# ScalarE takes both turned banks of each unit's last step, VectorE one of the other turned step; the slot table is laid out anew

## What was changed

ScalarE's `probs_low` copies, in step 3 of a unit, the second turned bank as well as the first; VectorE's `probs_high` returns at once in that step and copies only in step 1. The numbers of LAG are new. Within a unit of the heads, the order of the operations on TensorE and on GpSimd comes out as it was. On ScalarE `cat_small` now stands behind the exponentials of the slot in which `cat` runs, where it stood ahead of them; on VectorE `keep_low` (once in four units) runs about one slot earlier.

```diff
 LAG = {
-    "left": 1.8, "scores": 4.2, "turn": 7.8, "times_values": 12.65, "add_h2": 14.75,
-    "head_out": 13.7, "rows": 12.15,
-
-    "high_0": 8.95, "left_high": 2.55, "exps": 6.15, "probs_low": 8.3, "u_high": 13.25,
-    "cat_small": 13.65, "keep_high": 16.3, "rows_sb": 11.8,
-
-    "low_0": 9.0, "rows_low": 11.9, "left_low": 2.95, "recip": 6.75, "scale_max": 4.9, "probs_high": 8.7, "u_low": 13.45,
-    "cat": 14.3, "keep_low": 18.7, "take_out": 14.15, "leaky": 15.9,
-
-    "columns": 2.3, "send": 11.5,
-
-    "halves_2": 8.1, "double": 0.05, "values": 4.9, "negate": 5.4, "norm": 7.25, "add_x": 19.45,
+    "left": 1.55, "scores": 3.9, "turn": 7.55, "times_values": 12.25, "add_h2": 14.4,
+    "head_out": 13.2, "rows": 11.5,
+
+    "high_0": 9.0, "left_high": 3.1, "exps": 6.25, "probs_low": 9.05, "u_high": 13.45,
+    "cat_small": 14.5, "keep_high": 16.5, "rows_sb": 12.05,
+
+    "low_0": 9.35, "rows_low": 12.5, "left_low": 3.55, "recip": 6.7, "scale_max": 4.85, "probs_high": 8.6, "u_low": 13.45,
+    "cat": 14.0, "keep_low": 17.3, "take_out": 14.25, "leaky": 18.05,
+
+    "columns": 0.35, "send": 8.4,
+
+    "halves_2": 7.8, "double": 0.15, "values": 4.7, "negate": 5.65, "norm": 7.2, "add_x": 19.15,
 }
...
                 act.activation(probs(u, i, 0), turned(0), ACT.Copy).then_inc(S["p_low"], 1)
+                if i == NB - 1:
+                    act.activation(probs(u, i, 1), turned(1), ACT.Copy).then_inc(S["p_high"], 1)
...
             def probs_high(at, l):
                 u, i = l // NB, l % NB
-                if i in SENT:
+                if i in SENT or i == NB - 1:
                     return
```

## The program it belongs to

```python
def gat_layer(x, graph, W, b):
    h = x @ W
    s = jnp.einsum('bnd,bmd->bnm', h, h) * graph
    s = jnp.where(s == 0.0, NEG_INF, s)
    a = jax.nn.softmax(s, axis=2)
    return jnp.einsum('bnm,bmd->bnd', a, h) + b
# B, N, C_IN, HID, HEADS, C_OUT = (16, 512, 64, 128, 8, 64)
heads = jax.vmap(lambda W, b: gat_layer(flow_x, graph, W, b))(Wh, bh)
x = jax.nn.leaky_relu(cat, negative_slope=0.01)     # cat: heads side by side
out = gat_layer(x, graph, W_out, b_out)
...
x = _layernorm(x + _L1_gnn_ref(x, adj, ...), axis=-1)
```

## The kernel as it stood

| | before |
|---|---|
| median of 3 runs | 1194.95 us (1193.62 to 1195.28) |
| profiled execution, its own time | 1193.24 us |
| its span | 1191.4 us |
| TensorE busy | 1058.0 us (89%) |
| VectorE busy | 933.9 us (78%) |
| GpSimd busy | 885.9 us (74%) |
| ScalarE busy | 811.3 us (68%) |
| L579 exponentials on ScalarE, 128x512 | 576 of mean 714 ns, each with a read of the sum of mean 191 ns |
| L464 normalizing on GpSimd, 128x512 | 576 of mean 726 ns |
| L803 copy on VectorE, PSUM to SBUF, 128x512 | 144 of mean 681 ns |
| L608 small branch of the activation on ScalarE, 128x512 | 128 of mean 683 ns |

### Profiler output for the unedited kernel

One profiled execution on the slowest core, in us unless ns is written; L12 is line 12 of the kernel. 1 busy time (PEld: TensorE's weight loads), 2 busy tenths in 40 slices (PEclk: granted clock), 3 DMA queues, 4 the chain that ended last, 5 costly groups with the idle time before them and its releaser, 6 DMA issues.

```text
span 1191.4 us, 30733 instructions
## 1 busy us (share of the span) xinstructions
PE 1058.0 (89%) x10360; PEld 581.1 (49%) x10360; DVE 933.9 (78%) x2205; ACT 811.3 (68%) x1810; POOL 885.9 (74%) x1251
## 2 busy tenths in 40 slices
PE   6996899998999899898899989989999988789994
PEld 5552444454444454454454544544445555576471
DVE  6156788987888888788888889878888888474757
ACT  4343688887888788787877878878888877332131
POOL 2034888888888888788888888888888888633525
PEclk9998899999999999999999999999999999899997
DMA  6000434446335444334434443453354533100003
GB/s 146 1 1 15 100 82 92 97 81 104 85 81 98 90 96 92 81 80 104 85 80 101 78 99 90 87 100 82 87 99 75 90 81 81 36 1 1 1 1 70
DMA packets 343620, 87.87 MB, mean 74 GB/s; under 512 B 341968, under 2 KB 342992, under 8 KB 343504
## 3 DMA queue, kind: packets, MB, share of 16 engines
q1 hardware_dynamic: 343504, 86.16, 35.7%
HBM read 4.33 MB, written 2.10 MB: 5 GB/s over the span
## 4 chain that ended last, share of the span: by engine, by line
PE 32%; POOL 18%; DVE 17%; issue 17%; ACT 14%; DMA 1%; DVEq 0%; POOLq 0%; ACTq 0%; SPq 0%
POOL arena L464 9%; ACT arena L579 8%; PE PS L1071 6%; PE PS L951 5%; PE PS L1036 5%; DVE arena L784 4%; PE PS L932 4%; PE PS L1080 4%; PE PS L1026 3%; PE PS L1053 3%; DVE arena L803 2%; ACT arena L601 2%; POOL arena L477 2%; POOL negm L458 2%; PE PS L1102 2%
## 5 line engine op out<-in xcount | busy, mean ns | idle before, releaser
L464 POOL TENSOR_SCALAR arena<-arena,rinv 128x512 f32<-128x512 f32 x576 | 418.1, 726 | 88.0 <-DVE rinv L795 46.3
L579 ACT ACTIVATE arena<-arena,negm 128x512 f32<-128x512 f32 x576 | 409.4, 714 | 61.9 <-POOL negm L458 59.0
L784 DVE CUSTOM_DVE_ANT_0 arena<-PS,ADJX 128x512 f32<-128x512 f32 x576 | 370.7, 681 | 4.3 <-PE PS L1036 3.2
L1036 PE MATMUL PS<-arena 64*128 64x512 f16 x1728 | 238.2, 380 | 0.0
L1026 PE MATMUL PS<-MASK,IM 64*128 64x512 bf16 x1152 | 176.1, 382 | 38.5 <-DVE mx L784 28.5
L477 POOL TENSOR_TENSOR arena<-arena 128x512 f16<-128x512 f32 x144 | 163.7, 1157 | 9.4
L1071 PE MATMUL PS<-arena 128*64 128x256 f32 x1152 | 149.5, 404 | 11.7 <-issue 7.4
L1036 PEld LDWEIGHTS PS<-arena 64*128 64x128 f16 x1728 | 89.4, 95 | 99.8 <-issue 3.6
L608 ACT ACTIVATE arena<-PS,bhS 128x512 f32<-128x512 f32 x128 | 80.9, 683 | 75.1 <-PE PS L1092 75.1
L458 POOL TENSOR_TENSOR negm<-zero,mx 128x2 f32<-128x2 f32 x288 | 101.5, 352 | 33.7 <-DVE mx L784 10.8
L1053 PEld LDWEIGHTS PS<-ident,arena 64*128 64x128 f32 x2304 | 83.9, 138 | 83.8 <-issue 83.8
(11 more groups left out here) (129 smaller groups left out, 1520.0 us busy)
## 6 DMA issues: line engine op xcount, KB each, us to landing
arena<-arena SPq DMA_TRANSPOSE x320, 2.7
X<-in_x_dram SPq DMA_DIRECT2D x8, 256.0 KB, 5.0
out_dram<-X SPq DMA_DIRECT2D x3, 512.0 KB, 3.8
arena<-in_adj_dram SPq DMA_DIRECT2D x1, 1024.0 KB, 5.6
arena<-in_L_gnn_Wh_dram SPq DMA_DIRECT2D x2, 256.0 KB, 3.7
out_dram<-X SPq DMA_DIRECT2D x2, 256.0 KB, 2.6
arena<-in_L_gnn_W_out_dram SPq DMA_DIRECT2D x1, 256.0 KB, 3.6
arena<-in_L_gnn_weight_dram SPq DMA_DIRECT2D x2, 80.0 KB, 3.5
```

The source lines that it names most:

```text
L464: last = pool.tensor_scalar(E[:, r, e, :], E[:, r, e, :], rinv[:, r, e:e + 1], P_SCALE, ALU.mult, ALU.mult)
L579: last = act.activation(E[:, r, e, :], E[:, r, e, :], ACT.Exp, bias=negm[:, r, e:e + 1], accum_out=rsum[:, r, e:e + 1])
L784: dve.tensor_tensor_reduce(out=E[:, r, e, :], in0=scores_of(l)[e], in1=ADJX[:, l % NB, :], scale=1.0, scalar=-3.0e38, op0=ALU.mult, op1=AL ...
L1036: last = pe.matmul(bS[e], left_part[r, u % 2, block], right, start=False, stop=(way == 2), tile_position=(F * e, 0))
```

## Measured

The kernel now needs 0.9% more time.

The kernel after takes 1205.86 us (median of 6 runs, 1202.77 to 1208.04) against 1194.7 us before (median of 6 runs, 1193.62 to 1198.36): ratio 1.009, 95% interval 1.0077 to 1.0103. It is slower by 0.9%, some 11 us. The profiled execution took 1204.0 us, its span is 1202.2 us.

The account below looks back on a forecast made before the run. Pace set by a ring through all four engines in program order, tightest at GpSimd's wait for reciprocals: 72 x 0.57 = 41 us, of which a quarter to a third, some 12 us, would go, giving 1183 us, between 1165 and 1199.

Parts of the forecast that it names:

- ScalarE's idle time would hold the copy: On ScalarE, in each unit: one more copy, 0.59 us, which the engine's idle time can hold.
- VectorE's copy stood ahead of the reciprocal that GpSimd waited for: Ahead of GpSimd's normalizing: VectorE's 0.68 us copy stands right before the reciprocal for which GpSimd idled 0.76 us.
- The exponentials ahead of the small branch fill ScalarE's idle time: On ScalarE: exponentials put before the small branch can fill the idle time ahead of it, 54.8 us in 600.
- The rival: Small branch comes 0.7 us later, VectorE and TensorE wait, 0.17 us per unit counts: about 1207 us; slower, chance 0.22.

## Afterwards

### Why the prediction was wrong

The prediction was 1183 us, 12 us faster; the kernel took 1205.9 us, 11 us slower. The main cause is ScalarE's added copy, 0.58 us in each unit. A useless copy of about that size, put in the same place of the kernel before with VectorE left as it was, gave 1203.7 against 1194.1 us. With VectorE's copy taken away and ScalarE's cut to 4 elements the kernel took 1192.7 us. So the load on ScalarE costs 10 us, and VectorE's relief alone returns 1.5 us. The two do not simply add up: with the whole copy moved and the old table the kernel took 1204.6 us, no less than with the useless copy.

**The step that failed: ScalarE's idle time would hold the copy.** It was read from ScalarE's busy share (161 us in 200) and from 1.13 us of idle time ahead of the small branch of the activation. The shares came out about as forecast, 82% for ScalarE and 78% for VectorE; the place of the idle time decided. It lies elsewhere in the unit. The new copy stands in a run of ScalarE work that begins with exponentials waiting for GpSimd's negated maximum, goes on over the copies of the turned banks and the exponentials of two more steps, and ends with the copy of the attention product, for which VectorE's part of that copy and TensorE's output product wait. In the last unit of a graph, where ScalarE also keeps the graph's sum, this run had no idle time before, and the copy of the product started 0.17 us after the product was ready. With 0.48 us put into the run it started 0.74 us late, and TensorE idled 0.47 us ahead of the output product. These units grew from 11.9 to 12.7 us, in the kernel after, with the move alone and with the useless copy alike. In the chain of work that ended last, ScalarE's exponentials hold 8% of the span before and with the copy cut to 4 elements, 11% after and 13% with the useless copy. Two such units in a turn of the loop (8 units), over 8 turns, make 2 x 8 x 0.78 = 12.5 us, somewhat more than the whole loss; in the kernel after, the other units of a turn lost 1.65 us and its restart gained 2.00. That the load in this place costs the time is shown by the runs; that it does so through the copy of the product is read from the traces, and no run put that copy elsewhere.

**VectorE's copy stood ahead of the reciprocal that GpSimd waited for: true, but worth little.** The prediction took the first cause in line for the only one. A reciprocal here also waits for TensorE's scores of two steps on, and for the exponentials. With the copy gone it reached these waits earlier: 59.7 us in 600 for the scores, 20.4 us before. GpSimd's wait, hoped to fall by a quarter to a third, went from 28.4 to 33.0 us. Freed from the scores, the reciprocals waited for the exponentials; GpSimd's wait then fell to 22.9 us, below that of the kernel before, and the kernel still took 1203.9 us, no clear difference from the kernel after. So the length of that wait was no price for the time. The Trainium skill, Perfetto Trace Analysis, section Optimizing Scalar/DVE Operations, says that offloading work to ScalarE may make sense if VectorE is saturated. VectorE was busy for 170 us in 200, but taking a twentieth of its work away returned only 1.5 us in 1194, so the condition of that rule did not hold here in effect.

**The exponentials ahead of the small branch fill ScalarE's idle time: they did, but the gain did not outlast the added copy.** The 54.8 us of wait ahead of the small branch vanished, and 64 us more of wait for negated maxima came up in its place. The new table without the move, which has this order too, behaved as the prediction hoped: GpSimd's wait for reciprocals fell from 28.4 to 15.5 us, and the kernel took 1184.8 us. But that gain lies at the loop's restart, of which the prediction does not speak, and which number of the table brings it was not tried with the copy left in place. With the copy moved, putting the two back in their old order gave 1208.7 us (1203.8 to 1211.1), against 1205.9 with the new order.

**The rival named the right time for the wrong reason.** The prediction's other side was 1207 us, by a small branch that comes too late for VectorE and TensorE. Putting the small branch first again did not bring the time back, and with the old table, where it is first, the moved copy alone cost 10 us; so that mechanism is not the cause.

**A part that was not priced by itself: the new table.** Without the move it takes 1184.8 us, 9 us faster than before, and by the trace nearly all of its gain lies where the loop starts again (15.9 to 14.0 us per turn). Of this the whole change shows nothing: 1205.9 us with the new table, 1204.6 us with the old one, the copy moved in both. By the traces the new table does shorten the restart there, from 14.92 to 13.92 us, but the second unit of a turn grows from 11.79 to 12.70 us, and the first by 0.13. The order of the small branch has a part in both: with it put first again the first two units took 25.4 us together instead of 26.6, and the restart 15.6 instead of 13.9. Why the one gains where the other loses stays open.

### What to carry to other kernels

Where each engine runs a fixed order, its busy share need not show whether there is room for one more operation (here ScalarE was 80% busy, and 0.58 us per unit cost 10 us): look at the idle time between the place of the new operation and the next thing that another engine waits for, and do it in the busiest variant of the loop body (here one unit in four), not in a typical one. Price the two halves of a move apart: a useless copy added on the receiver, and a copy cut to a few elements on it, told in two runs here which half cost 10 us and which brought 1.5. When a slot table changes along with the work, time the table alone; here it hid a gain of 9 us.

### What was not expected of the hardware

The restart of the loop, once in 8 units, costs more than an ordinary unit's interval of some 12 us, and how much changed with the table: the interval that holds it took 15.9 us before (14.8 to 16.6 from turn to turn) and 14.0 us with the new table alone. In the trace of the kernel after TensorE shows there 2.29 us of idle time that no other engine ends:

```profile
501.55 1.95 PE L1073 MATMUL PS<-arena 128*64 128x256 f32 x16 [2.29 <-issue]
```

In the kernel before, TensorE's longest idle time at the restart is 2.1 to 2.5 us as well, so this part is not what the table changed.

A ScalarE copy from PSUM of 4 elements per partition still took 160 ns where one of 512 took 583 ns.
